# A decoder block on one core: batch 3's feature map as plain fp32 products, and a new order of the units on every engine

**Profiler page.** How to read it: one execution, slowest core, us unless ns; L and a number is a source line. 1 busy time by engine, 2 the same in 40 slices (tenths; PEclk the granted TensorE clock), 3 DMA queues, 4 the chain that set the end, 5 groups by cost and what they waited for, 6 DMA issues and landing times.

```text
span 437.1 us, 8223 instructions
## 1 busy us (share of the span) xinstructions
PE 423.9 (97%) x2732; PEld 272.7 (62%) x2732; DVE 367.5 (84%) x668; ACT 303.0 (69%) x766; POOL 154.4 (35%) x199
## 2 busy tenths in 40 slices
PE   8999999999999999999999999999999999989897
PEld 6755463566456766566655875566566765467776
DVE  5798777989999887688989898689998989768875
ACT  3868987776796673767788576765788675717642
POOL 2263211118241732208252535107631252453510
PEclk9999999999999999999999999999999999999999
DMA  8679004508200005533203001841101200000001
GB/s 286 226 247 328 18 0 147 191 0 276 85 29 1 1 12 183 190 118 105 71 26 120 2 2 49 288 166 55 46 1 49 73 1 1 1 24 2 1 26 48
DMA packets 22593, 38.23 MB, mean 87 GB/s; under 512 B 2840, under 2 KB 7704, under 8 KB 22296
## 3 DMA queue, kind: packets, MB, share of 16 engines
q1 hardware_dynamic: 22552, 37.71, 25.7%
HBM read 23.02 MB, written 14.68 MB: 86 GB/s over the span
## 4 chain that ended last, share of the span: by engine, by line
PE 75%; DVE 9%; ACT 7%; issue 7%; POOL 1%; DMA 1%; ACTq 0%; DVEq 0%; POOLq 0%
PE av_bank L929 24%; PE s_pair L915 8%; PE m_bank L860 7%; PE m_bank L864 6%; DVE nmax L1460 3%; PE m_bank L1082 3%; ACT e_sb L1222 3%; PE m_bank L1172 3%; PE m_bank L1147 2%; PE m_bank L1094 2%; PE m_bank L989 2%; PE m_bank L1007 2%; PE m_bank L949 2%; PE m_bank L1111 1%; PE m_bank L964 1%
## 5 line engine op out<-in xcount | busy, mean ns | idle before, releaser
L1222 ACT ACTIVATE e_sb<-s_pair,nmax 128x512 f32<-128x512 f32 x256 | 173.9, 690 | 63.8 <-DVE nmax L1460 63.6
L1460 DVE TENSOR_REDUCE nmax<-s_pair 128x2 f32<-128x1024 f32 x128 | 153.2, 1214 | 22.4 <-PE s_pair L915 21.8
L929 PE MATMUL av_bank<-e_sb,v_sb 128*64 128x512 f32 x512 | 119.4, 601 | 1.3 <-DVE ot_lo L1472 0.7
L1765 POOL TENSOR_TENSOR v_sb<-v_sb,rsum 128x256 f32<-128x256 f32 x64 | 40.1, 629 | 153.7 <-DVE rsum L1468 153.6
L929 PEld LDWEIGHTS av_bank<-e_sb,v_sb 128*64 128x64 f32 x512 | 33.1, 136 | 61.3 <-issue 54.9
L915 PE MATMUL s_pair<-q_st,k_st 64*128 64x512 f32 x256 | 53.6, 464 | 1.1 <-ACT e_sb L1222 1.0
L1222 ACT ACTIVATION_READ_ACCUMULATOR e_sb<-s_pair,nmax 128x1 f32 x256 | 52.8, 206 | 0.0
L915 PEld LDWEIGHTS s_pair<-q_st,k_st 64*128 64x128 f32 x256 | 22.0, 184 | 36.9 <-ACT e_sb L1222 19.6
L860 PE MATMUL m_bank<-wo_hi,ot_hi 128*128 128x256 f32 x128 | 36.4, 290 | 0.0
L1774 POOL TENSOR_TENSOR rstd<-veps,power 128x2 f32<-128x2 f32 x24 | 17.1, 712 | 51.9 <-DVE veps L1528 51.9
L864 PE MATMUL m_bank<-wo_lo,ot_hi 128*128 128x256 f32 x128 | 34.9, 278 | 0.0
(11 more groups left out here) (202 smaller groups left out, 812.8 us busy)
## 6 DMA issues: line engine op xcount, KB each, us to landing
q_st<-q_parts SPq DMA_DIRECT2D x31, 256.0 KB, 3.7
k_st<-k_parts SPq DMA_DIRECT2D x31, 256.0 KB, 3.6
k_parts<-qkt_hi SPq DMA_DIRECT2D x7, 512.0 KB, 3.1
k_parts<-qkt_lo SPq DMA_DIRECT2D x7, 512.0 KB, 4.1
q_parts<-qkt_hi SPq DMA_DIRECT2D x8, 256.0 KB, 2.0
q_parts<-qkt_lo SPq DMA_DIRECT2D x8, 256.0 KB, 2.5
out<-x_sb SPq DMA_DIRECT2D x7, 256.0 KB, 2.2
x_sb<-in_x SPq DMA_DIRECT2D x3, 512.0 KB, 5.8
```

Source lines behind the costliest of these rows:

```text
L929: mm = pe.matmul(av_bank[n % AV_BANKS][64 * par:64 * par + 64, :], v_sb[:, m, 2 * p + par, :], e_sb[:, (4 * q + 2 * i + par) % E_RING, :], ...
L1222: act.activation(e_sb[:, g % E_RING, :], s_pair[k // 2][:, k % 2, :], ACT.Exp, bias=nmax[:, g % 8:g % 8 + 1], accum_out=esum[:, q % 4, k:k ...
L1460: dve.tensor_reduce(nmax[:, at:at + 2], s_pair[i][:, :, :], AX_X, ALU.max, negate=True)\
L1765: pool.tensor_tensor(v_sb[:, m:m + 2, 2 * p:2 * p + 2, :], v_sb[:, m:m + 2, 2 * p:2 * p + 2, :], rsum[:, q % 4, :].rearrange("p (m h) -> p ...
```

**Old kernel.**

| what | value |
|---|---|
| median of 3 runs | 439.36 us (439.32 to 439.68) |
| profiled execution | span 437.1 us |
| TensorE (PE) busy | 423.9 us, 97% |
| VectorE (DVE) busy | 367.5 us, 84% |
| ScalarE (ACT) busy | 303.0 us, 69% |
| GpSimd (POOL) busy | 154.4 us, 35% |
| last value product ends | at 383.9 us of the span |
| chain that ended last, by engine | PE 75%, DVE 9%, ACT 7%, issue 7% |

**Computes.**

```python
def _feature_map(x, fm_w, fm_b):
    z = jnp.einsum('nshd,ed->nshe', x, fm_w) + fm_b
    return jnp.concatenate([jnp.exp(z), jnp.exp(-z)], axis=-1)

x = x + _L0_attn_ref(_layernorm(x), query_proj, key_proj, value_proj, output_proj)   # 16 heads, 512 x 512 scores
x = x + _L0_xattn_ref(ctx_1024, ctx_1024, _layernorm(x), fm_w, fm_b, fc_w, fc_b)      # 64 context rows
x = x + _L0_ffn_ref(_layernorm(x), W_r, W_k, W_v, mu_r, mu_k)                         # sigmoid(r) * (relu(k)^2 @ W_v)
```

**Modification.** For batch 3, ScalarE copies the transposed rows whole, in fp32, to slots 8 and 9 of the ring of exponentials, VectorE's subtraction for xt2_lo is not done, and z is four plain fp32 products of 64 rows by 256 columns (two groups of columns, two row tiles) in place of twelve fp32r ones. Batches 0 to 2 keep the split form. The lists of all engines are laid out anew: nearly every place differs, and TensorE's new list has 186 changes of tile mode. Behind the last value product TensorE had 41 units and has 45; t3 (2, half 1), fr (2, half 0), fv (2, half 0) and kv of batch 3 stood ahead of it. Of the seven late fillers, six stood among the units behind it and one at the end; now three stand among them and four at the end. What follows is cut: of the two tables, only entries around the end and a few quads.

```diff
--- before.py
+++ after.py
@@ -29,137 +29,69 @@
 V_ON_DVE = (1, 3)
 X_TILES = 4
 
-LAST_HALF = (B - 1, (1,))
+LAST = B - 1
+LAST_HALF = (LAST, (1,))
 
 BANKED = {"frv", "first", "t1", "qk", "v", "op", "t2", "kv", "kf", "z", "xs", "pt", "pv", "fc", "t3", "fr", "fk", "fv"}
 
...
-    ("warm", 0, (6, 1), dict(pe=377)),
-    ("warm", 0, (7, 1), dict(pe=390)),
-    ("warm", 0, (11, 1), dict(pe=397)),
-    ("warm", 0, (12, 1), dict(pe=384)),
-    ("warm", 0, (14, 1), dict(pe=362)),
-    ("warm", 0, (15, 1), dict(pe=374)),
-    ("warm", 0, (16, 1), dict(pe=364)),
-    ("fk", 2, (1,), dict(pe=369, act=445, pool=128)),
-    ("fr", 2, (0,), dict(pe=345, act=427)),
-    ("fr", 2, (1,), dict(pe=370, act=444)),
-    ("fv", 2, (0,), dict(pe=354, dve=391, sp=57)),
-    ("fv", 2, (1,), dict(pe=382, dve=423, sp=58)),
-    ("ln3", 2, (1,), dict(dve=381, pool=117)),
-    ("mix", 2, (1,), dict(dve=392, pool=121)),
-    ("t3", 2, (1,), dict(pe=352, act=432)),
-    ("fc", 3, (1,), dict(pe=389, dve=428)),
-    ("fk", 3, (0,), dict(pe=391, act=463)),
-    ("frv", 3, (1,), dict(pe=396)),
-    ("kv", 3, (), dict(pe=337, dve=370)),
-    ("op", 3, (1, 0), dict(pe=357, dve=394)),
-    ("t2", 3, (0,), dict(pe=361, act=434, dve=399)),
-    ("t2", 3, (1,), dict(pe=365, act=437, dve=401)),
-    ("t3", 3, (1,), dict(pe=393, act=464)),
-    ("xs", 3, (0,), dict(pe=366)),
-    ("z", 3, (0,), dict(pe=363)),
-    ("z", 3, (1,), dict(pe=368)),
-    ("z", 3, (1, 1), dict(act=442)),
...
+    ("fc", 3, (1,), dict(pe=386, dve=425)),
+    ("fk", 2, (1,), dict(pe=374, act=450, pool=132)),
+    ("fk", 3, (0,), dict(pe=388, act=463)),
+    ("fr", 2, (0,), dict(pe=358, act=434)),
+    ("fr", 2, (1,), dict(pe=377, act=456)),
+    ("frv", 3, (1,), dict(pe=393)),
+    ("fv", 2, (0,), dict(pe=367, dve=409, sp=57)),
+    ("fv", 2, (1,), dict(pe=387, dve=428, sp=58)),
+    ("kv", 3, (), dict(pe=360, dve=397)),
+    ("ln3", 2, (1,), dict(dve=390, pool=120)),
+    ("mix", 2, (1,), dict(dve=398, pool=123)),
+    ("op", 3, (1, 0), dict(pe=353, dve=391)),
+    ("t2", 3, (0,), dict(pe=359, act=433)),
+    ("t2", 3, (1,), dict(pe=363, act=437)),
+    ("t3", 2, (1,), dict(pe=357, act=432)),
+    ("t3", 3, (1,), dict(pe=390, act=464)),
+    ("warm", 0, (6, 1), dict(pe=362)),
+    ("warm", 0, (7, 1), dict(pe=395)),
+    ("warm", 0, (11, 1), dict(pe=370)),
+    ("warm", 0, (12, 1), dict(pe=397)),
+    ("warm", 0, (14, 1), dict(pe=396)),
+    ("warm", 0, (15, 1), dict(pe=371)),
+    ("warm", 0, (16, 1), dict(pe=394)),
+    ("xs", 3, (0,), dict(pe=364)),
+    ("z", 3, (0,), dict(pe=361)),
+    ("z", 3, (1,), dict(pe=365)),
+    ("z", 3, (1, 1), dict(act=441)),
...
 ATTENTION = [
-    dict(scores=(13, 14), weigh=24, max=(14, 15), exp=(13, 14, 16, 17), rsum=21, scale=3),
...
-    dict(scores=(187, 190), weigh=198, max=(206, 209), exp=(228, 230, 232, 233), rsum=214, scale=61, ot_hi=243, ot_lo=223),
-    dict(scores=(192, 195), weigh=208, max=(213, 215), exp=(237, 238, 239, 240), rsum=224, scale=63),
...
-    dict(scores=(351, 353), weigh=356, max=(386, 387), exp=(428, 429, 430, 431), rsum=390, scale=120, ot_hi=433, ot_lo=393),
+    dict(scores=(13, 15), weigh=24, max=(14, 16), exp=(13, 14, 15, 17), rsum=19, scale=4),
...
+    dict(scores=(186, 189), weigh=201, max=(205, 208), exp=(228, 229, 231, 233), rsum=213, scale=61, ot_hi=246, ot_lo=229),
+    dict(scores=(191, 197), weigh=211, max=(211, 217), exp=(236, 237, 240, 241), rsum=225, scale=64),
...
+    dict(scores=(348, 349), weigh=352, max=(383, 385), exp=(426, 428, 429, 430), rsum=387, scale=119, ot_hi=431, ot_lo=389),
 ]
@@ -738,6 +739,10 @@
 
             return e_sb[:, n % 8, :] if n >= 8 * (B - 1) else sx[:, n % X_TILES, :]
 
+        def xt2_whole(half):
+
+            return e_sb[:, 8 + half, :].rearrange("p (c n) -> p c n", c=DC)
+
         def exp_by_head(n):
 
 
@@ -1051,6 +1056,17 @@
                 units = bank_units("z", b, (half,))
                 for unit in units:
                     wait_bank(pe, unit)
+                if b == LAST:
+                    wait_emptied(pe, ("t2", b, (half,)))
+                    for gg in range(DC):
+                        for r, unit in enumerate(units):
+                            rows = slice(64 * r, 64 * r + 64)
+                            mm = pe.matmul(bank(unit)[:, gg * HALF:(gg + 1) * HALF],
+                                           fm_sb[rows, r].rearrange("p h s e -> p (h s e)"), xt2_whole(half)[rows, gg, :],
+                                           start=True, stop=True)
+                            if gg == DC - 1:
+                                mm.then_inc(filled[uses[unit][0]], 1)
+                    return
                 pe.wait_ge(xt2_hi_ready, 2 * b + half + 1)
                 if b == 0:
                     pe.wait_ge(fm_cut, 2)
@@ -1315,6 +1331,10 @@
             def t2(b, half):
                 unit = ("t2", b, (half,))
                 wait_filled(act, unit)
+                if b == LAST:
+                    act.activation(xt2_whole(half), bank(unit)[:, :].rearrange("p (c n) -> p c n", c=DC), ACT.Copy)\
+                       .then_inc(emptied[uses[unit][0]], 1)
+                    return
                 if (b, half) != (0, 0):
 
                     pb, ph = (b, 0) if half else (b - 1, 1)
```

More of the change, by code:

```diff
@@ new lines @@
+    ("cut", 0, ("k",), dict(act=1, dve=8)),
+    ("cut", 0, ("o",), dict(act=11, pool=3)),
+    ("cut", 0, ("q",), dict(act=2, dve=5)),
+    ("cut", 0, ("v0",), dict(act=6, dve=9)),
+    ("cut", 0, ("v1",), dict(act=7, pool=2)),
+    ("fc", 0, (0,), dict(pe=133, dve=148)),
+    ("fc", 0, (1,), dict(pe=153, dve=172)),
+    ("fc", 1, (0,), dict(pe=227, dve=255)),
+    ("fc", 1, (1,), dict(pe=243, dve=275)),
+    ("fc", 2, (0,), dict(pe=325, dve=361)),
+    ("fc", 2, (1,), dict(pe=343, dve=388)),
@@ new lines @@
+    ("fc", 3, (0,), dict(pe=380, dve=418)),
+    ("fc", 3, (1,), dict(pe=386, dve=425)),
+    ("feat", 0, (), dict(act=21, dve=21)),
+    ("first", 0, (0,), dict(pe=9, act=8, dve=10)),
+    ("first", 0, (1,), dict(pe=10, act=9, dve=11)),
+    ("fk", 0, (0,), dict(pe=158, act=197, pool=56)),
+    ("fk", 0, (1,), dict(pe=192, act=234, pool=65)),
+    ("fk", 1, (0,), dict(pe=257, act=316, pool=85)),
+    ("fk", 1, (1,), dict(pe=289, act=353, pool=98)),
+    ("fk", 2, (0,), dict(pe=346, act=425, pool=117)),
@@ new lines @@
+    ("fk", 2, (1,), dict(pe=374, act=450, pool=132)),
+    ("fk", 3, (0,), dict(pe=388, act=463)),
+    ("fk", 3, (1,), dict(pe=392, act=466)),
+    ("fr", 0, (0,), dict(pe=169, act=212)),
+    ("fr", 0, (1,), dict(pe=206, act=254)),
+    ("fr", 1, (0,), dict(pe=273, act=333)),
+    ("fr", 1, (1,), dict(pe=301, act=367)),
+    ("fr", 2, (0,), dict(pe=358, act=434)),
+    ("fr", 2, (1,), dict(pe=377, act=456)),
+    ("fr", 3, (0,), dict(pe=389, act=465)),
+    ("fr", 3, (1,), dict(act=467)),
+    ("frv", 3, (1,), dict(pe=393)),
@@ new lines @@
+    ("fv", 0, (0,), dict(pe=183, dve=204, sp=37)),
+    ("fv", 0, (1,), dict(pe=216, dve=237, sp=38)),
+    ("fv", 1, (0,), dict(pe=288, dve=321, sp=54)),
+    ("fv", 1, (1,), dict(pe=312, dve=343, sp=55)),
+    ("fv", 2, (0,), dict(pe=367, dve=409, sp=57)),
+    ("fv", 2, (1,), dict(pe=387, dve=428, sp=58)),
+    ("fv", 3, (0,), dict(pe=391, dve=431, sp=59)),
+    ("fv", 3, (1,), dict(dve=432, sp=60)),
+    ("kf", 0, (0,), dict(pe=46, act=61)),
+    ("kf", 0, (1,), dict(pe=58, act=76)),
+    ("kv", 0, (), dict(pe=72, dve=82)),
@@ L67 @@
[L67 to L78, removed]
@@ L169 @@
     ("ld", 1, (6,), dict(sp=26)),
[L170 to L180, removed]
@@ new lines @@
+    ("ln1", 1, (1,), dict(dve=37, pool=9)),
+    ("ln1", 2, (0,), dict(dve=62, pool=16)),
+    ("ln1", 2, (1,), dict(dve=66, pool=37)),
+    ("ln1", 3, (0,), dict(dve=254, pool=76)),
+    ("ln1", 3, (1,), dict(dve=259, pool=78)),
+    ("ln2", 0, (0,), dict(dve=97, pool=25)),
+    ("ln2", 0, (1,), dict(dve=106, pool=27)),
+    ("ln2", 1, (0,), dict(dve=195, pool=55)),
+    ("ln2", 1, (1,), dict(dve=206, pool=60)),
+    ("ln2", 2, (0,), dict(dve=302, pool=89)),
+    ("ln2", 2, (1,), dict(dve=310, pool=93)),
@@ new lines @@
+    ("ln2", 3, (0,), dict(dve=392, do=394, pool=121)),
+    ("ln2", 3, (1,), dict(dve=395, do=396, pool=122)),
+    ("ln3", 0, (0,), dict(dve=159, pool=46)),
+    ("ln3", 0, (1,), dict(dve=176, pool=51)),
+    ("ln3", 1, (0,), dict(dve=262, pool=79)),
+    ("ln3", 1, (1,), dict(dve=289, pool=87)),
+    ("ln3", 2, (0,), dict(dve=365, pool=111)),
+    ("ln3", 2, (1,), dict(dve=390, pool=120)),
+    ("ln3", 3, (0,), dict(dve=419, do=420, pool=133)),
+    ("ln3", 3, (1,), dict(dve=426, do=427, pool=134)),
@@ new lines @@
+    ("load", 0, ("fc",), dict(sp=14)),
+    ("load", 0, ("feat",), dict(sp=1)),
+    ("load", 0, ("o",), dict(sp=0)),
+    ("load", 0, ("rest",), dict(sp=13)),
+    ("load", 0, ("x1",), dict(sp=5)),
+    ("mix", 0, (0,), dict(dve=169, pool=48)),
+    ("mix", 0, (1,), dict(dve=199, pool=57)),
+    ("mix", 1, (0,), dict(dve=278, pool=82)),
+    ("mix", 1, (1,), dict(dve=306, pool=94)),
```

(259 more changed lines are left out.)

447 lines of the change are left out of this document (78 added, 369 removed).

**Forecast.** It took TensorE to set the pace up to the last value product, with a waiting chain behind; -3.6 us ahead, +1.8 us behind and -0.7 us for the map gave -2.5 us, so 436.9 us, range 433.8 to 440.0 us.

**Outcome.** Change in run time: -0.77%.

The new kernel takes 436.35 us (five runs, 435.35 to 436.57) where the old one takes 439.36 us (five runs, 439.32 to 439.68): ratio 0.9923, 95% interval 0.9913 to 0.9934. It is 3.0 us faster.

What follows compares the result with a forecast made beforehand.

Steps and rivals of the forecast that it cites:

- the sign: Whole kernel: faster by over 0.2%, chance 0.70; within 0.2%, 0.12; slower, 0.18.
- The step ahead of the last value product: Up to the last value product: four units moved behind it, about 4.4 us of TensorE work, end it 3.6 us earlier.
- The rest of the order: Order apart from the four moved units: neutral, as TensorE has almost no idle time left to win there.
- The step behind the last value product: Chain after the last value product: moved units and VectorE work add 1.8 us; fr, t3 and kv fall into first waits.
- +1.3 us for fv between fc and fk: Tail, batch 2's second half: fv stands where a 0.43 us filler stood, adding 1.3 us.
- +0.5 us for VectorE: Tail after the last value product: VectorE work of kv and mix moves in, adding 0.5 us.
- The map: Batch 3's feature map: subtraction and two late product pairs go, taking 0.7 us off the end over both halves.
- The rival: Bulk: moved score pairs and evictions make TensorE wait 0.07 us at each of 64 quads, 4.5 us, giving 441.5 us; slower 0.18.

**Why the prediction was right, and which of its terms were not.**

**Main cause.** The new kernel is 3.0 us faster, 436.35 against 439.36 us, and 2.2 us of it are the new order: with the new order and the old feature map the kernel took 437.22 us, ratio 0.9950 (0.9937 to 0.9962). What the new order saves is time in which TensorE is recorded as busy: with the order alone it is 396.78 us from the first value product to the end, where it was 399.13 us, 2.35 us less for the same work. The new list has fewer changes of tile mode, 186 in place of 198 and 14 fewer in that stretch, and a run with 24 more of them and the same work put 0.17 us on each, so that 14 are 2.4 us. That is an estimate: the price comes from a run that added changes, and none took only them away. The rest is the feature map, 0.9 us in the new order (437.22 to 436.35 us); with the old order and the new map the kernel took 438.96 us, 0.45 us below the old kernel beside it (ratio 0.9990, 0.9982 to 0.9999). That the last value product ends at 376.4 us of the span in place of 383.8 us is for the most part a shift of work: behind it the kernel now takes 58.2 us in place of 53.3 us.

**The predicted time, 436.9 us, and the sign held.** The sum was -3.6 us ahead of the last value product, +1.8 us behind it, -0.7 us for the map. The profiled executions give -7.9 us between the first and the last value product, +4.9 us behind it and +0.5 us ahead. The total of -2.5 us fits by luck: two terms were each far too small, and their errors cancelled.

**The step ahead of the last value product was mis-sized.** The prediction had four units' work, 4.4 us less a little, gone there, and counted the rest of the order as neutral. From the first to the last value product the new kernel takes 349.3 us in place of 357.2 us, 7.9 us less. Of it 4.4 us are the four units (two of 1.73 us, two of 0.45 us). "The rest of the order I count as neutral, since TensorE has almost no idle left to win there" is the step that failed: part of busy TensorE was overhead that the records count as busy. Between the first and the last value product the old order has 179 changes of tile mode and the new one 165. With 24 more of them and the same work the kernel took 440.90 us in place of 436.35 us; that stretch grew by 4.16 us at nearly unchanged idle time, 0.17 us a change. At that price 14 fewer are worth 2.4 us, an estimate. Idle time in the stretch fell by 0.5 us (3.8 to 3.2 us, length less busy time). About 0.6 us of the 7.9 us stays unexplained. The Trainium skill, TensorEngine Tiling (Array Packing), Key Properties, says that a change of tiling mode drains TensorE; the trace agrees, with 0.17 us for each change here.

**Moving units behind is not simply worth their length.** The prediction took 3.6 us off the end of the last value product for the move of four units. With these four, and mix of batch 2's second half, moved behind it in the old order the kernel took 446.67 us, 7.2 us more than before. There the last exponential started 352.4 us after the first value product in place of 353.6 us: 1.2 us for 4.4 us of work and 3 changes of tile mode taken away. TensorE's idle time between the first and the last value product grew from 3.8 to 7.0 us. The last quads run in large part at the pace of scores, maximum and exponential, and TensorE had done those units in its waits. In its profiled execution 2.8 us of the loss are the clock, which fell behind a wait of 3.1 us, so that the last 16 records of value products took 6.42 us in place of 3.66 us; a wait of 3.7 us for VectorE's part of kv came behind them. The run shows that the move can lose, not what it is worth in the new order.

In the new order the quads are ahead well before the four units' old places: the 232nd of the 256 exponentials starts at 340.6 us in place of 348.6 us, and the last at 372.8 us in place of 380.2 us. The lead doesn't grow steadily: at the 96th there is none (130.7 against 130.1 us), at the 128th it is 6.7 us, at the 160th 2.2 us. A lead is not a gain by itself, as other units wait for it and are done later. Which of the hundreds of changed places make it was not taken apart.

**The step behind the last value product was mis-sized.** It had +1.3 us for fv between fc and fk, +0.5 us for VectorE. The first held: from the end of fc to the last t3 it is 5.18 us (418.61 to 423.79 us) where it was 3.89 us (422.46 to 426.35 us), 1.3 us more. The second was wrong by far. Up to the first maximum of batch 3's softmax it is 14.9 us behind the last value product, where it was 12.2 us: 2.7 us more. kv's six VectorE operations, 3.0 us in front of that maximum, are 1.9 us of it, as with kv alone back ahead of the last value product it is 13.0 us. The other 0.8 us was not taken apart; mix takes 1.6 us of VectorE there too. A third term was missing from the sum: the clock falls behind a wait of 1.9 us in this part. With two fillers moved into the wait the clock stayed full and the part took 57.0 us in place of 58.2 us, 1.2 us less, though the median time (436.27 us) doesn't show it. Of the 4.9 us, then, 2.7 us stand ahead of that maximum and 1.2 us are the clock; the 1.0 us left holds fv's 1.3 us.

**The map: size about right.** It was put at 0.7 us for both halves. Measured are 0.45 us (old order) and 0.9 us (new order, by medians; the two intervals, 0.9913 to 0.9934 and 0.9937 to 0.9962, don't meet). Its steps were a little off. Four products side by side were to take 0.87 us; their eight records of 64 x 256 span 1.13 us. They were to end 0.5 us earlier; in the first half they end 1.27 us behind ScalarE's copy in place of 1.62 us, and the exponential starts 1.28 us behind it in place of 1.64 us, so 0.4 us earlier. VectorE lost two subtractions of 0.68 us.

**The rival, a slower kernel through waits in the bulk, didn't come,** though it was a real danger (its time, 436.9 us and 4.5 us more, is 441.4 us, not 441.5 us). TensorE's idle time between the first and the last value product fell from 3.8 to 3.2 us. But with the four units put back into the new order the kernel took 449.83 us, since TensorE waited 5.9 us for GpSimd's mix and 3.2 us for exponentials, and the clock fell behind the first wait: single units moved in such a list do cost what the rival feared, and more.

**What to carry to other kernels.**

A unit in the list of a busy engine is worth its length only where that engine sets the pace. Before taking one away, look at the loop around it: if the next landmark (here the last exponential) is held by another engine, the unit was filling a wait, and its removal can even cost, as the clock may fall in the gap. When an order is judged, count the changes of tile mode: here each is 0.17 us that the records show as busy, so that no list of waits shows them. What is moved behind the main loop should be priced on every engine; the 0.45 us of kv on TensorE were 3.0 us on VectorE in front of the next chain, and made it 1.9 us later. And where starts scatter by 1 us, compare stretches between landmarks: they showed 1.2 us that the medians hid.

**What was not expected of the hardware.**

- A change between full, row and column tiles costs 0.17 us, in busy time and not in idle time: with 24 more of them TensorE's busy time from first to last value product went from 346.10 to 350.38 us.
- Behind a wait of TensorE of 3.1 us the granted clock was 0.56 on average over 6.4 us, where it had been 1.00, and 16 records that took 3.66 us took 6.42 us. The Trainium skill, TensorE: Matmul & The Clock Gate, section HAM oscillation, tells of kernels whose products after each wait start at the lower clock; here the trace agrees, by those two figures.
- The clock fell in the new kernel as well, behind a wait of 1.9 us, to a mean of 0.70 over 4 us. From the first softmax maximum to the end that profile is 43.3 us long, where three profiles at the full clock have 42.1 to 42.2 us. The times of whole runs didn't show it: spans of 434.4 to 434.6 us with the fall, 433.5 and 434.8 us without it.
